# Expert tiles in same-expert pairs: one weight copy and 256-column products for a pair

## The chip, the core and the metric

The kernel runs on one core of a Trainium2 chip. The metric is the device time of one execution in microseconds (us). PE is TensorE (PEld its weight loads), DVE is VectorE, ACT is ScalarE, POOL is GpSimd, SP is the engine that issues most DMAs. All data is float32 unless said otherwise.

## What is computed

For 8192 tokens of width 256, a state-space block with a feed-forward part of 688 columns and, beside it, a mixture of 32 experts of which each token picks 8, all added to the input:

```python
xn = layernorm(x)
# "attn": u = rmsnorm(xn); h_t = lam * h_(t-1) + u @ B.T;  x1 = xn + h @ C.T + D_skip * u
#         x1 + (silu(z @ w1.T) * (z @ w3.T)) @ w2.T        with z = rmsnorm(x1)
# "ffn":  scores = sigmoid(xn @ gate_w.T); 4 of 8 groups, then the top 8 of 32 experts
g = silu(einsum('th,eih->tei', h, w_gate)); u = einsum('th,eih->tei', h, w_up)
routed = einsum('tei,ehi->th', g * u * combine[:, :, None], w_down)   # combine: 8 non-zeros of 32 per token
shared = silu(h @ sh_gate.T) * (h @ sh_up.T) @ sh_down.T
return x + attn + routed + shared
```

## The kernel before

The tokens are 64 tiles of 128, worked in 16 groups of four tiles, and for the experts in two halves of 32 tiles. The program has these stages, in each engine's own written order; semaphores alone tie the engines together.

- **Logits** (to about 80 us): all groups are normalised and multiplied by the router weights.
- **Dense groups 0 to 8** (about 80 to 545 us): `pe_group` runs eight steps of gate/up products (`gu_product`, L1170) and down products (`down_product`, L1187); ACT makes the gate (L610), DVE the product `h_tile` (L934) and, between the `h_tile`s, the routing. The order on DVE is fixed by `dve_group` and `route`: `r_bases` (L792 to L808) follows the last step of groups 0 and 3; `r_slot_table`, `r_weights` stand between the first and the second `h_tile` of groups 1 and 4 (halves 0 and 1), `r_tile_experts` (L831 to L839) between the second and the third. A product of PE may start once the `h_tile` two steps before it is made.
- **Slots.** Every (token, expert) choice gets a slot in the DRAM table `sorted_rows` of its half: `base` is the first slot of its expert, the expert's rows fill whole tiles of 128. A half has 288 tiles, enough for 256 full ones and one started tile for each of 32 experts. SP first fills the last 32 tiles with zero rows (L366), then, when the starts are known, writes one zero tile over each expert's last tile (L375, POOL L499). After that POOL scatters the rows with 256 indirect DMAs for each half (L508), back to back.
- **Expert stage** (about 549 to 1576 us): 288 pairs of tiles, 144 for each half. A pair is two neighbouring tiles, which may belong to two experts. For pair n:
  - SP loads the 256 rows into one of four buffers (`load_rows`, L422). It does so after the outputs of pair n - 4 are made and their store is issued (L444).
  - PE transposes them (`r_transpose`, L1243), ACT copies them out (`rT_copy`, L642).
  - DVE copies gate and up weights from the resident expert weights at an address from a register, one copy of 128x512 for each tile (`copy_weights`, L1020).
  - PE multiplies (`e_gu`, L1254): 8 products of 128 columns. Each float32 product shows as two MATMUL and two LDWEIGHTS records.
  - ACT makes the gate (L647), DVE the product (`e_hidden`, L1028), PE the down product (`e_down`, L1268), ACT and DVE scale one tile each (`e_out`, L657 and L1037).
  - PE's order is `e_gu(n)`, `r_transpose(n + 1)`, `e_down(n - 1)`. DVE's is `copy_weights(n + 1)`, `e_hidden(n)`, `e_out(n - 1)`.
  - From pair 150 on, in 32 of the pairs, DVE also sums the eight gathered results of a token tile of half 0 after its `e_out` (`combine`, L949 to L957); POOL gathers them (L519).
- **Dense groups 9 to 15** with the sums of half 1 (about 1576 to 1951 us).

The tile of a pair decides the weights through `te_u`, a table of the expert of each tile, made by counting how many experts' tile ends (`endt`) lie at or below the tile's number:

```python
do(tt(te_cmp, tile_f.unsqueeze(2).to_broadcast([P, TE_C, E]),
      endt.unsqueeze(1).to_broadcast([P, TE_C, E]), ALU.is_ge))
do(nc.vector.tensor_reduce(te_f, te_cmp, AX_X, ALU.add))
```

## Time and profile before

| | |
|---|---|
| median of 3 runs | 1950.06 us (1949.67 to 1950.9) |
| the profiled execution | 1952.9 us, its span 1951.2 us |
| busy share of the span | PE 91%, PEld 69%, DVE 53%, ACT 33%, POOL 54% |
| mean granted PE clock | 0.971 |
| expert stage, from the first to the last gate on ACT (L647) | 554.8 to 1576.7 us |

The busy share is a mean over stages with different limits, so each stage is read by itself. In the rows that follow, a number in brackets is the idle time of the engine before the instruction, with what ended it; "x16" merges 16 records, the time is from the first start to the last end.

### The profile page before, as it was taken

How to read it: one execution, taken by the hardware profiler on the slowest of the kernel's cores; microseconds unless marked ns; L12 is line 12 of the kernel's file. 1: busy time of each engine (PE TensorE's matmuls, PEld its weight loads, DVE VectorE, ACT ScalarE, POOL GpSimd, SP SyncE). 2: the span in 40 equal slices, each digit the busy share in tenths (PEclk: the TensorE clock that was granted, in tenths of full speed). 3: DMA queues.
4: the chain of work that ended last, by engine and by line, in shares of the span. 5: the costliest groups of instructions: out<-in, count | busy, mean ns of one | idle time of the engine just before them, and what ended most of it. 6: DMA issues, size and time to landing. Idle time of an engine off the chain costs nothing.

```text
span 1951.2 us, 30921 instructions
## 1 busy us (share of the span) xinstructions
PE 1771.2 (91%) x9896; PEld 1343.0 (69%) x9896; DVE 1037.7 (53%) x2464; ACT 653.4 (33%) x1349; POOL 1044.2 (54%) x1058
## 2 busy tenths in 40 slices
PE   6798898999989999999999888888988869999995
PEld 3454565666578888888988777777777756666663
DVE  6587455333234454444545555555656545556554
ACT  5621222222224444444444343333333422222220
POOL 0003777777777777730004645454544147777776
PEclk9899998999989999999999999999999979999997
DMA  6804334563778988875557877777777653333333
GB/s 209 255 15 145 137 125 180 177 245 123 268 232 278 283 275 278 278 229 170 173 171 221 250 238 228 228 232 219 230 231 225 202 169 114 116 110 102 105 105 105
DMA packets 262613, 374.53 MB, mean 192 GB/s; under 512 B 30916, under 2 KB 227640, under 8 KB 261688
## 3 DMA queue, kind: packets, MB, share of 16 engines
q1 hardware_dynamic: 212392, 227.51, 38.3%
q0 software_dynamic: 49920, 145.03, 22.7%
q8 instruction: 82, 1.34, 0.3%
q14 instruction: 75, 0.61, 0.1%
q10 hardware_dynamic: 144, 0.03, 0.0%
HBM read 189.47 MB, written 182.98 MB: 191 GB/s over the span
## 4 chain that ended last, share of the span: by engine, by line
PE 64%; DMA 16%; DVE 12%; issue 3%; SPq 2%; ACT 1%; DVEq 1%; POOL 1%; POOLq 0%; ACTq 0%
PE ps L1170 18%; DMA arena<-sorted_rows 15%; PE ps L1254 13%; PE ps L1187 10%; PE ps L1268 9%; PE ps L1243 5%; DVE arena L1037 2%; DVE xe L949 2%; PE ps L1152 1%; PE ps L1123 1%; PE ps L1090 1%; PE ps L1139 1%; DVE xe L950 1%; SPq L444 1%; PE ps L1162 1%
## 5 line engine op out<-in xcount | busy, mean ns | idle before, releaser
L519 POOL DMA_INDIRECT xe<-results,slots x512 | 523.0, 1022 | 568.5 <-DMA results<-arena 240.8
L1254 PE MATMUL ps<-arena 128*128 128x128 f32 x4608 | 588.4, 281 | 45.4 <-DVE arena L1020 44.5
L1254 PEld LDWEIGHTS ps<-arena 128*128 128x128 f32 x4608 | 538.7, 192 | 115.2 <-ACT arena L642 60.4
L508 POOL DMA_INDIRECT sorted_rows<-big,slots x256 | 258.1, 1008 | 84.3 <-issue 77.8
L1268 PE MATMUL ps<-big,arena 128*128 x1152 | 297.3, 381 | 0.3 <-DVE arena L1028 0.3
L508 POOL DMA_INDIRECT sorted_rows<-xe,slots x256 | 251.6, 983 | 78.1 <-issue 78.1
L1170 PE MATMUL ps<-arena,w 128*128 128x512 f32 x640 | 287.7, 592 | 0.0
L934 DVE TENSOR_TENSOR arena<-arena,ps 128x512 f32<-128x512 f32 (+1 forms) x128 | 88.0, 688 | 330.0 <-ACT arena L610 328.8
L1020 DVE COPY arena<-big 128x512 f32 x576 | 228.9, 439 | 63.6 <-issue 63.3
L610 ACT ACTIVATE arena<-ps 128x512 f32<-128x512 f32 (+1 forms) x128 | 76.3, 596 | 544.9 <-PE ps L1170 501.0
L647 ACT ACTIVATE arena<-ps 128x256 f32<-128x256 f32 x288 | 110.6, 384 | 426.1 <-PE ps L1254 426.1
L1037 DVE TENSOR_SCALAR arena<-ps,arena 128x256 f32<-128x256 f32 x288 | 139.1, 483 | 210.4 <-PE ps L1268 210.3
L1028 DVE TENSOR_TENSOR arena<-arena,ps 128x256 f32<-128x256 f32 x288 | 120.9, 420 | 200.8 <-ACT arena L647 200.7
L1243 PE MATMUL ps<-ident,arena 128*128 128x128 f32 x1152 | 179.5, 279 | 45.1 <-DMA arena<-sorted_rows 43.8
L1268 PEld LDWEIGHTS ps<-big,arena 128*128 128x128 f32 x1152 | 196.8, 191 | 15.6 <-issue 0.7
L1170 PEld LDWEIGHTS ps<-arena,w 128*128 128x128 f32 x640 | 121.6, 190 | 118.9 <-issue 114.8
L642 ACT ACTIVATE arena<-ps 128x512 f32<-128x512 f32 x288 | 172.0, 597 | 84.8 <-PE ps L1243 73.8
L1187 PE MATMUL ps<-w,arena 128*128 128x256 f32 (+1 forms) x768 | 186.2, 385 | 1.7 <-DVE arena L934 1.7
L1187 PEld LDWEIGHTS ps<-w,arena 128*128 128x128 f32 (+1 forms) x768 | 142.8, 191 | 50.7 <-issue 31.1
L1243 PEld LDWEIGHTS ps<-ident,arena 128*128 128x128 f32 x1152 | 130.9, 142 | 62.4 <-DMA arena<-sorted_rows 55.1
L657 ACT ACTIVATE arena<-ps,arena 128x256 f32<-128x256 f32 x288 | 136.6, 474 | 109.1 <-PE ps L1268 109.1
L1170 PE MATMUL ps<-arena,shgu 128*128 128x512 f32 x256 | 121.9, 632 | 7.0 <-DVEq L788 7.0
(160 smaller groups left out, 1204.9 us busy)
## 6 DMA issues: line engine op xcount, KB each, us to landing
arena<-sorted_rows SPq DMA_DIRECT2D x288, 288.0 KB
results<-arena SPq DMA_DIRECT2D x288, 256.0 KB, 2.7
big<-in_x SPq DMA_DIRECT2D x32, 512.0 KB, 4.4
sorted_rows<-big SPq DMA_DIRECT2D x2, 4608.0 KB, 23.8
xe<-results,slots POOLq DMA_INDIRECT x512, 3.1
out<-xe SPq DMA_DIRECT2D x64, 128.0 KB, 2.0
sorted_rows<-big SPq DMA_DIRECT2D x48, 144.0 KB, 1.8
big<-in_wexp SPq DMA_DIRECT2D x1, 5632.0 KB, 19.4
```

The lines of the kernel that those rows point to most:

```text
L508: pool.indirect_dma_start(out=sorted_rows[half], out_offset=bass.IndirectOffsetOnAxis(ap=slots[:, half * HT + t, k:k + 1], axis=0), in_=ro ...
L519: pool.indirect_dma_start(out=gathered_at[i % RING][:, k, :], out_offset=None, in_=results[half], in_offset=bass.IndirectOffsetOnAxis(ap=s ...
L642: nc.scalar.activation(rT[n % 2], ps[:, n % 2, :], ACT.Copy).then_inc(rT_ready, 1)
L657: nc.scalar.activation(ey[n % RING][:, 0, :], ps[:, 4 + 2 * (n % 2), 0:D], ACT.Copy, scale=rows[n % RING][:, 0, ds(e + D, 1)]).then_inc(ey ...
L1020: last = nc.vector.tensor_copy(wgu[n % 2][:, s, :], big[:, ds(at_w, 4 * INNER)])
L1028: tt(eh[n % 2], eg[n % 2], ps[:, 2 + n % 2, :].rearrange("p (s u i) -> p s u i", s=2, u=2)[:, :, 1, :], ALU.mult).then_inc(eh_ready, 1)
L1037: tsc(ey[n % RING][:, 1, :], ps[:, 5 + 2 * (n % 2), 0:D], rows[n % RING][:, 1, ds(e + D, 1)], None, ALU.mult).then_inc(ey_dve, 1)
L1170: last = mm(ps[:, 2 + 2 * (s % 2) + u, :], w[:, u, c, lo:lo + P], src[:, c, :], start=c == 0, stop=c == DC - 1)
L1187: last = mm(ps[:, 6 + t // 2, (t % 2) * D:(t % 2 + 1) * D], h[c % HR][at_p, t * P:(t + 1) * P], w, start=False, stop=s == CH - 1 and t % 2 ...
L1243: last = tp(ps[:, n % 2, j * P:(j + 1) * P], rows[n % RING][:, s, c * P:(c + 1) * P], ident[:, :])
L1254: last = mm(ps[:, 2 + n % 2, (2 * s + u) * P:(2 * s + u + 1) * P], wgu[n % 2][:, s, at_w:at_w + INNER], rT[n % 2][:, (2 * s + c) * P:(2 * ...
L1268: last = mm(ps[:, 4 + 2 * (n % 2) + s, 0:D], eh[n % 2][:, s, :], big[:, ds(at_w + 2 * D, D)], start=True, stop=True)
```

## The change

- Every expert's tiles are split into an even part (`two`, its tiles rounded down to an even count) and at most one odd tile (`odd`). The even parts of all experts come first in `sorted_rows`, the odd tiles of all experts after them, from tile `first_odd` on, which is 256 or the end of the even parts, whichever is larger. So the first `SAME` = 128 pairs of each half hold two tiles of one expert (or tiles that no row fills); the last 16 may hold two experts.
- In these 128 pairs `copy_weights` makes one copy and not two, and `e_gu` makes 4 products of 256 columns and not 8 of 128. The last 16 pairs are worked as before. The order of blocks in `rT` and in the PSUM bank changes so that the two tiles of a pair lie side by side.
- The routing gets more work on DVE: `r_bases` 30 instructions for 17, `r_slot_table` three passes over 128x1024, `r_tile_experts` 13 instructions for 6.
- The zero fill in front covers 64 tiles of each half and not 32, since only the first 224 (`USED`) are sure to be written.

```diff
--- before.py
+++ after.py
@@ -59,6 +59,10 @@
     PAIRS = NTILE // 2
     ALL = HALVES * PAIRS
     NSLOT = NTILE * P
+
+
+    SAME = HT * K // 2
+    USED = 2 * SAME - E
     SPAN = NSLOT + E * P
     TE_C = -(-NTILE // P)
     RING = 4
@@ -149,6 +153,10 @@
         max8 = scratch(2 * 8 * K).rearrange("p (b t k) -> p b t k", b=2, k=K)
         top_slots = scratch(HT * K)
         ne, ntf, endt, base, nt_f, ones_e, full_f, full, unused_f, unused_i = (scratch(E) for _ in range(10))
+
+        two_f, two, odd, end_odd, apart, cut, first_odd, te_odd, te_late = (logits[:, k * E:(k + 1) * E] for k in range(9))
+        two_u = two_f.bitcast(U32)
+        first_odd, te_odd, te_late = first_odd[:, 0:1], te_odd[:, 0:TE_C], te_late[:, 0:TE_C]
         nt_u, full_u, unused_u = nt_f.bitcast(U32), full_f.bitcast(U32), unused_i.bitcast(U32)
         in_part = nt_f
         den = scratch(HT)
@@ -310,6 +318,10 @@
 
             return part_late[g % 3] if g in LATE else part_early[g % 2]
 
+        def one_expert(n):
+
+            return n % PAIRS < SAME
+
         def pair_rows(of_halves, n):
 
             at_row = n % PAIRS * 2 * P
@@ -363,9 +375,9 @@
 
             sp.wait_ge(routing_consts_made, 1)
             for half in range(HALVES):
-                sp.dma_start(sorted_rows[half][HT * K * P:NSLOT, :]
+                sp.dma_start(sorted_rows[half][USED * P:NSLOT, :]
                              .rearrange("(t p) w -> p t w", p=P),
-                             pad_row.unsqueeze(1).to_broadcast([P, E, ROW])).then_inc(padded[half], 16)
+                             pad_row.unsqueeze(1).to_broadcast([P, NTILE - USED, ROW])).then_inc(padded[half], 16)
 
             def store_padding(half, es):
                 sp.wait_ge(starts_ready, half + 1)
@@ -645,7 +657,7 @@
 
                 act.wait_ge(egu_ready, n + 1)
                 nc.scalar.activation(
-                    eg[n % 2], ps[:, 2 + n % 2, :].rearrange("p (s u i) -> p s u i", s=2, u=2)[:, :, 0, :], ACT.Silu
+                    eg[n % 2], ps[:, 2 + n % 2, 0:2 * P].rearrange("p (s i) -> p s i", s=2), ACT.Silu
                 ).then_inc(eg_ready, 1)
 
             def e_out(n):
@@ -796,18 +808,36 @@
                 nc.vector.memset(ones_e, 1.0)
                 nc.vector.tensor_copy(unused_f, unused_u)
                 nc.vector.tensor_copy(full, full_u)
+                tsc(two_u, nt_u, 1, None, ALU.logical_shift_right)
                 do(nc.vector.tensor_copy(ntf, nt_u))
-                do(nc.vector.tensor_tensor_scan(endt, ones_e, ntf, 0.0, ALU.mult, ALU.add))
-                do(tt(base, endt, ntf, ALU.subtract))
+                do(nc.vector.tensor_copy(two, two_u))
                 tt(in_part, ntf, full, ALU.subtract)
-                do(tt(full, full, base, ALU.add))
+                do(tsc(two, two, 2.0, None, ALU.mult))
+                tt(odd, ntf, two, ALU.subtract)
+                do(nc.vector.tensor_tensor_scan(endt, ones_e, two, 0.0, ALU.mult, ALU.add))
+                do(nc.vector.tensor_tensor_scan(end_odd, ones_e, odd, 0.0, ALU.mult, ALU.add))
+                tsc(first_odd, endt[:, E - 1:E], float(2 * SAME), None, ALU.max)
+                tt(base, endt, two, ALU.subtract)
+                do(tsc(cut, two, float(P), None, ALU.mult))
+                do(tsc(end_odd, end_odd, first_odd, None, ALU.add))
+                do(tt(apart, end_odd, odd, ALU.subtract))
+                tt(full, full, base, ALU.add)
+                do(tt(apart, apart, endt, ALU.subtract))
+                do(tt(odd, odd, apart, ALU.mult))
+                do(tt(full, full, odd, ALU.add))
                 do(tt(full, full, unused_f, ALU.subtract))
                 do(tt(full, full, in_part, ALU.mult))
+                tsc(base, base, float(P), 1.0, ALU.mult, ALU.add)
+                tsc(apart, apart, float(P), None, ALU.mult)
                 do(tt(full, full, unused_f, ALU.add))
-                do(tsc(base, base, float(P), 1.0, ALU.mult, ALU.add))
                 tsc(pad_starts[half], full, float(P), None, ALU.mult).then_inc(starts_ready, 1)
 
             def r_slot_table(half):
+
+                by_expert, past = (a.rearrange("p (e t) -> p e t", t=HT) for a in (work, wt))
+                do(tt(past, by_expert, cut.unsqueeze(2).to_broadcast([P, E, HT]), ALU.is_ge))
+                do(tt(past, past, apart.unsqueeze(2).to_broadcast([P, E, HT]), ALU.mult))
+                do(tt(work, work, wt, ALU.add))
                 do(tt(te(slot_t).rearrange("p t e -> p e t"), work.rearrange("p (e t) -> p e t", t=HT),
                       base.unsqueeze(2).to_broadcast([P, E, HT]), ALU.add))
                 do(tt(slot_t, slot_t, sel, ALU.mult))
@@ -832,7 +862,15 @@
                 do(tt(te_cmp, tile_f.unsqueeze(2).to_broadcast([P, TE_C, E]),
                       endt.unsqueeze(1).to_broadcast([P, TE_C, E]), ALU.is_ge))
                 do(nc.vector.tensor_reduce(te_f, te_cmp, AX_X, ALU.add))
-                do(tsc(te_f, te_f, float(E - 1), None, ALU.min))
+                do(tt(te_cmp, tile_f.unsqueeze(2).to_broadcast([P, TE_C, E]),
+                      end_odd.unsqueeze(1).to_broadcast([P, TE_C, E]), ALU.is_ge))
+                tsc(te_late, tile_f, first_odd, None, ALU.is_ge)
+                tsc(te_f, te_f, float(E - 1), None, ALU.min)
+                do(nc.vector.tensor_reduce(te_odd, te_cmp, AX_X, ALU.add))
+                do(tsc(te_odd, te_odd, float(E - 1), None, ALU.min))
+                do(tt(te_odd, te_odd, te_f, ALU.subtract))
+                do(tt(te_odd, te_odd, te_late, ALU.mult))
+                do(tt(te_f, te_f, te_odd, ALU.add))
                 if half:
                     dve.wait_ge(te_stored[half - 1], 16)
                 tsc(te_u[:, 0, :], te_f, float(WEXP), None, ALU.mult)
@@ -1015,7 +1053,7 @@
 
                 if n >= 2:
                     dve.wait_ge(egu_ready, n - 1)
-                for s in range(2):
+                for s in range(1 if one_expert(n) else 2):
                     at_w = dve.snap(offsets[n // 2 % 3][2 * (n % 2) + s], min_val=0, max_val=(E - 1) * WEXP)
                     last = nc.vector.tensor_copy(wgu[n % 2][:, s, :], big[:, ds(at_w, 4 * INNER)])
                 last.then_inc(wgu_ready, 1)
@@ -1025,7 +1063,7 @@
                 dve.wait_ge(eg_ready, n + 1)
                 if n >= 2:
                     dve.wait_ge(ey_ready, n - 1)
-                tt(eh[n % 2], eg[n % 2], ps[:, 2 + n % 2, :].rearrange("p (s u i) -> p s u i", s=2, u=2)[:, :, 1, :],
+                tt(eh[n % 2], eg[n % 2], ps[:, 2 + n % 2, 2 * P:].rearrange("p (s i) -> p s i", s=2),
                    ALU.mult).then_inc(eh_ready, 1)
 
             def e_out(n):
@@ -1239,7 +1277,7 @@
                 pe.wait_ge(rows_loaded[n % RING], 16 * (n // RING + 1))
                 for s in range(2):
                     for c in range(DC):
-                        j = 2 * s + c
+                        j = 2 * c + s
                         last = tp(ps[:, n % 2, j * P:(j + 1) * P], rows[n % RING][:, s, c * P:(c + 1) * P], ident[:, :])
                 last.then_inc(rposed, 1)
 
@@ -1247,13 +1285,14 @@
 
                 pe.wait_ge(rT_ready, n + 1)
                 pe.wait_ge(wgu_ready, n + 1)
-                for s in range(2):
+                of_s = [(0, 2)] if one_expert(n) else [(0, 1), (1, 2)]
+                for s, end in of_s:
                     for u in range(2):
                         for c in range(DC):
                             at_w = (2 * c + u) * INNER
-                            last = mm(ps[:, 2 + n % 2, (2 * s + u) * P:(2 * s + u + 1) * P],
+                            last = mm(ps[:, 2 + n % 2, (2 * u + s) * P:(2 * u + end) * P],
                                       wgu[n % 2][:, s, at_w:at_w + INNER],
-                                      rT[n % 2][:, (2 * s + c) * P:(2 * s + c + 1) * P],
+                                      rT[n % 2][:, (2 * c + s) * P:(2 * c + end) * P],
                                       start=c == 0, stop=c == DC - 1)
                 last.then_inc(egu_ready, 1)
 
```

The order of PE in the expert stage. Before, from a pair in the middle on: the products of a pair (L1254), the transposes of the next (L1243), the down products of the one before (L1268), the register work between them.

```order
L1254 MATMUL ps<-arena 128x128 x8
L1243 MATMUL ps<-ident,arena 128x128 x4
L1267 ISA
L1268 MATMUL ps<-big,arena 128x256
L1267 ISA
L1268 MATMUL ps<-big,arena 128x256
L1235 TENSOR_LOAD te_row
L1254 MATMUL ps<-arena 128x128 x8
L1243 MATMUL ps<-ident,arena 128x128 x4
```

The same place in the changed kernel, where L1293 is `e_gu`, L1281 `r_transpose` and L1307 `e_down`:

```order
L1293 MATMUL ps<-arena 128x256 x4
L1281 MATMUL ps<-ident,arena 128x128 x4
L1306 ISA
L1307 MATMUL ps<-big,arena 128x256
L1306 ISA
L1307 MATMUL ps<-big,arena 128x256
L1273 TENSOR_LOAD te_row
L1293 MATMUL ps<-arena 128x256 x4
L1281 MATMUL ps<-ident,arena 128x128 x4
```

Eight products of 128 columns became four of 256; nothing else moved.

The order of DVE in the expert stage: before, from the scaled output of one pair (L1037) over the two weight copies (L1020) to the hidden product (L1028) and the next output.

```order
L1037 TENSOR_SCALAR arena<-ps,arena 128x256
L1019 ISA
L1020 COPY arena<-big 128x512
L1019 ISA
L1020 COPY arena<-big 128x512
L1028 TENSOR_TENSOR arena<-arena,ps 128x256
L1037 ISA
L1037 TENSOR_SCALAR arena<-ps,arena 128x256
```

The changed kernel, from the same instruction (L1075 is `e_out`, L1058 the copy, L1066 `e_hidden`):

```order
L1075 TENSOR_SCALAR arena<-ps,arena 128x256
L1057 ISA
L1058 COPY arena<-big 128x512
L1066 TENSOR_TENSOR arena<-arena,ps 128x256
L1075 ISA
L1075 TENSOR_SCALAR arena<-ps,arena 128x256
```

One copy, with the register instruction ahead of it, is gone from each of these pairs.

The order of DVE in group 1, before: the end of `r_bases`, the first `h_tile` (L934), `r_slot_table` (L811 to L817) and the start of `r_weights`.

```order
L807 TENSOR_SCALAR big<-big 128x32
L808 TENSOR_SCALAR big<-big 128x32
L934 TENSOR_TENSOR arena<-arena,ps 128x512
L811 TENSOR_TENSOR big<-big 128x32x32
L813 TENSOR_TENSOR big<-big 128x1024
L815 MAX big<-big 128x8 x32
L817 TENSOR_SCALAR slots<-big 128x256
L821 TENSOR_TENSOR big<-big 128x1024
```

The changed kernel there (L972 is `h_tile`, L841 to L847 what L811 to L817 were):

```order
L833 TENSOR_SCALAR big<-big 128x32
L972 TENSOR_TENSOR arena<-arena,ps 128x512
L838 TENSOR_TENSOR big<-big 128x1024
L839 TENSOR_TENSOR big<-big 128x1024
L840 TENSOR_TENSOR big<-big 128x1024
L841 TENSOR_TENSOR big<-big 128x32x32
L843 TENSOR_TENSOR big<-big 128x1024
L845 MAX big<-big 128x8 x32
L847 TENSOR_SCALAR slots<-big 128x256
```

Three passes over 128x1024 (L838 to L840) now stand between the first `h_tile` and the slot table. Ahead of it, `r_bases` has 13 instructions more.

## Rows read from the trace of the kernel before

**Rows 1.** The page: busy us (share of the span) xinstructions.
```profile
PE 1771.2 (91%) x9896; PEld 1343.0 (69%) x9896; DVE 1037.7 (53%) x2464; ACT 653.4 (33%) x1349; POOL 1044.2 (54%) x1058
```

**Rows 2.** Windows: length, busy us by engine, granted PE clock, DMA share, GB/s.
```profile
650.00:700.00 50.00, 47.80 (x356) 42.97 (x355) 24.59 (x58) 21.83 (x45) 38.17 (x39) 1.00 0.90 280
...
100.00:120.00 20.00, 19.10 (x77) 11.83 (x76) 17.28 (x54) 3.48 (x6) 0.00 (x0) 1.00 0.01 1
```

**Rows 3.** Timeline of a quiet stretch, all engines: start us, us, engine, line, operation.
```profile
900.60 0.47 SPq L422 DMA_DIRECT2D arena<-sorted_rows  x1
...
902.47 1.86 PEld L1254 LDWEIGHTS ps<-arena 128*128 128x128 f32 x16 [0.22 <-ACT arena L642]
902.48 2.04 PE L1254 MATMUL ps<-arena 128*128 128x128 f32 x16
...
904.36 0.60 PE L1243 MATMUL ps<-ident,arena 128*128 128x128 f32 x4
...
904.79 1.03 PE L1268 MATMUL ps<-big,arena 128*128 x4
...
904.99 0.60 ACT L642 ACTIVATE arena<-ps 128x512 f32<-128x512 f32 x1
...
905.66 2.04 PE L1254 MATMUL ps<-arena 128*128 128x128 f32 x16
```

**Rows 4.** The chain that ended last, 0 to 700 us: start us, us, what.
```profile
520.74 1.73 PE ps L1187 x8
522.46 3.43 PE ps L1170 x8
...
573.31 1.87 PE ps L1254 x16
```

**Rows 5.** Waits of 540 to 1010 us, then of 1010 to 1580 us: us, times, longest.
```profile
PEld ps L1243 <- DMA arena<-sorted_rows: 24.0, 29, 1.9
...
PE ps L1254 <- DVE arena L1020: 43.8, 32, 2.1
...
PEld ps L1243 <- DMA arena<-sorted_rows: 31.2, 55, 2.5
```

**Rows 6.** Timeline around one sum of gathered results, 1160 to 1190 us.
```profile
1163.10 0.76 DVE L1020 COPY arena<-big 128x512 f32 x2 [0.45 <-issue]
...
1164.01 2.02 PE L1254 MATMUL ps<-arena 128*128 128x128 f32 x16 [1.61 <-DVE arena L1020]
```

**Rows 7.** DVE in the routing of half 0, timeline.
```profile
156.90 0.19 DVE L801 TENSOR_TENSOR big<-big 128x32 f32<-128x32 f32 x1
...
157.12 0.19 DVE L802 TENSOR_TENSOR big<-big 128x32 f32<-128x32 f32 x1
157.23 0.18 DVE L803 TENSOR_TENSOR big<-big 128x32 f32<-128x32 f32 x1
...
165.82 1.22 DVE L821 TENSOR_TENSOR big<-big 128x1024 f32<-128x1024 f32 x1
```

**Rows 8.** DVE's product that opens group 4, timeline of 290 to 345 us.
```profile
317.92 0.69 DVE L934 TENSOR_TENSOR arena<-arena,ps 128x512 f32<-128x512 f32 x1 [0.96 <-ACT arena L610]
```

**Rows 9.** PE after stalls in groups 1 and 4, timelines.
```profile
171.34 1.99 PE L1187 MATMUL ps<-shd,arena 128*128 128x256 f32 x8 [1.70 <-DVE arena L934]
...
310.69 10.00 PE L1170 MATMUL ps<-arena,shgu 128*128 128x512 f32 x16 [3.50 <-DVEq L788]
...
330.63 3.42 PE L1187 MATMUL ps<-shd,arena 128*128 128x256 f32 x8 [1.75 <-DVE arena L934]
```

**Rows 10.** SP's queue, timeline; then two rows of the DMA view (KB, us to landing).
```profile
68.95 10.88 SPq L366 DMA_DIRECT2D sorted_rows<-big  x2
...
504.74 24.59 SPq L388 DMA_DIRECT2D big<-in_wexp  x5
...
sorted_rows<-big SPq DMA_DIRECT2D x2, 4608.0 KB, 23.8
...
big<-in_wexp SPq DMA_DIRECT2D x4, 1152.0 KB, 15.0
```

## The prediction

> **What bounds the kernel now.** I read the page first, then the busy times by stretch, then the timeline of one pair, the chain and the waits of the expert stage, and last the routing in groups 1 and 4. PE is busy 91% of the span [rows 1], so a change that shortens PE's work can pay. The windows show a second limit: with the scatter running beside the pairs the DMA share is 0.90 [rows 2].
>
> The timeline of a quiet stretch shows the rhythm of a pair [rows 3]. `e_gu` starts at 902.48, the transposes of the next pair at 904.36: 1.88 us. They take 0.43 until the down products at 904.79. ACT starts to copy the transposes out at 904.99, needs 0.60, and the next `e_gu` starts at 905.66. The interval is 3.18 us. It is a ring of PE and ACT: `e_gu` (1.88), then 1.30 for transposes, latency and copy, in which the down products fit. Whatever `e_gu` loses, the interval loses, until something else is late.
>
> The next thing late is the row load. The load issued at 900.60 is for the transposes at 904.36 [rows 3], so it may take 3.76 us. 288 intervals of 3.18 would be 916 us, but the stage takes about 1022. The waits say what ends the rest: weight loads of transposes waited for row loads 29 times in the first half and 55 times in the second, 55 us in all, and `e_gu` waited 32 times, 43.8 us, for DVE's weight copies [rows 5]. These 32 are the sums of gathered results: DVE runs L949 to L957, then two copies, 0.76 us, and `e_gu` starts when they end [rows 6].
>
> **The products.** The chain has 1.87 us for the 16 records of `e_gu`, 0.117 each, and 1.73 for eight records of 256 columns of L1187, 0.216 each [rows 4]. The new `e_gu` has eight records of 256 columns, so it takes 1.73: 0.15 less than the 1.88 of the timeline. Half the weight loads go, but their time was hidden: 16 loads run for 1.86 us beside the 2.04 us of the products [rows 3]. With 2 x 128 such pairs the sum is 256 x 0.15 = **38.4 us less** if nothing else waits.
>
> The Trainium skill (TensorE: Matmul & The Clock Gate, Part 3, "The mechanism") says that a weight load overlaps products in flight only when it goes to another row group. By it the eight removed loads would give their whole time back, and the sum would be several times larger. This trace does not agree: loads and products of full height overlap in it.
>
> **The weight copies.** In a quiet pair the removed copy buys nothing, since PE waits for ACT there. Behind a sum it does. Two copies take 0.76 us [rows 6]; the second is worth 0.34. From one `e_gu` over the sum to the `e_gu` after next the path loses 0.15 (the first `e_gu`) and 0.34, where two free intervals lose 0.30. That is 0.19 more for some 28 of the 32 sums (8 of 9 pairs have one copy): **5 us less**.
>
> **What the row loads take back.** The load for a pair must land before transposes that stand one interval and one `e_gu` after the `e_gu` during which it is issued. Each becomes 0.15 shorter, so the allowance falls from 3.76 to 3.46 us. A load that was late before is 0.30 later against PE now. With the 84 late loads [rows 5] that is 84 x 0.30 = **25 us back**. Loads that took between 3.46 and 3.76 become late too; how many the rows do not tell. Against that, a late load gives the next two more time, and one that was late behind a long sum is counted too high. I set both to cancel. From below: had every loaded row been early, nothing would come back; from above: were all 288 late, 86 us would, more than there is to lose. I stay at 84, the count itself. The expert stage so gains 38.4 + 5 - 25 = 18 us.
>
> **The routing.** On DVE, a small step that waits for the one before comes 0.22 us after it (156.90 to 157.12), one that doesn't 0.11 (157.12 to 157.23), and a pass over 128x1024 takes 1.22, with the same 0.03 of waiting 1.25 [rows 7]. `r_bases` has 13 instructions more, six of them in the chain of waits: 6 x 0.22 + 7 x 0.11 = 2.1 us. `r_slot_table` has three passes more: 3.75 us. `r_tile_experts` has seven more: about 1.4 us. All stand between DVE's `h_tile`s, for which PE waits. In half 0 PE sat idle 1.70 us before the down product at 171.34, until the second `h_tile` of group 1 came [rows 9]: nothing hides more work ahead of it, so 2.1 + 3.75, less some 0.1 that I allow for DVE's own idle time, is **5.7 us** more. In half 1 DVE was idle 0.96 us before the first `h_tile` [rows 8], which takes part of `r_bases`; PE waits there too (1.75 us, [rows 9]), and **4.9 us** more is left. The tile experts come after the second `h_tile`, beside a gate/up product of 3.4 us, and cost nothing on PE; without that cover they would cost 1.4 each.
>
> These stalls also cost clock. After 3.50 us of stall the 16 products of L1170 took 10.00 us, where the chain has 3.43 for eight at full clock [rows 4], 6.9 for 16: 3.1 lost, the clock at 1.2 GHz and not 2.4. After 1.75 us in group 4 the eight products of L1187 took 3.42 for 1.9 (1.5 lost); after 1.70 us in group 1 they lost nothing, 1.99 [rows 9]. The new stalls are 7.4 and 6.7 us. I expect each to lose 2.5 us; group 4 already pays 1.5. So **3.5 us** more; the bounds are 0 and 2 x 3.1 = 6.2. Routing costs 5.7 + 4.9 + 3.5 = 14.1 us, between 10 and 17.
>
> **What costs nothing.** The larger zero fill: two DMAs of 4.6 MB land in 23.8 us [rows 10], now twice that, from 69 to some 130 us at worst, with nearly no other DMA in the 20 us looked at (share 0.01 [rows 2]) and SP not needed before the zero tiles that follow `r_bases`, past 157 us [rows 7]. Would it reach that far, each us beyond would delay the scatter, which has slack: the last weights are issued by 529.3 and take 15.0 [rows 10], while the expert stage starts at 549 now and about 14 later then. The scatter itself starts about 2 us later (`r_bases`). So some 12 us of the busy stretch no longer lie beside pairs: **1 us less**, at the 24 us of waits in its 300.
>
> **The sum.** -18 + 14.1 - 1 = -5 us. Against its own profiled execution (span 1951.2, 1952.9 with what lies around it) that is 1946 for the span; the median of the runs is 1950.06, so I forecast **1945 us**. Under 0.2% (3.9 us) is about what a measurement can't tell from no change.
>
> **The rivals.**
> - *As forecast*, 0.60. Its own range is 1937 to 1953: routing 10 to 17, expert stage 12 to 23. Of it faster 0.38, same 0.20, slower 0.02.
> - *The row loads become the pace* and eat the gain, 0.22, slower. In the stretches with scatter or gather beside them (share 0.90 [rows 2]) the usual load may take nearly the allowance. The price: with N late loads the stage gains 43.4 - 0.30 N, and routing costs 13.1 net, so from N = 101 on nothing is left. With 120 late loads it is 43.4 - 36 = 7.4, and the time 1950 - 7.4 + 13.1 = 1956. For it speaks that 84 are late already; against it that load and store together take much less than an interval in the quiet stretch.
> - *The late loads are set by other traffic and come no later against the shorter interval*, 0.12, faster. Then 25 us don't come back: 1950 - 43 + 13 = 1920; with half of them back 1932.
> - *Weight loads were on the path after all* (the skill's rule), 0.02, faster. A pair's eight loads at 0.117 each would give 0.94, but loads of at least 3.2 us allow only 0.28 an interval: 256 x 0.28 = 72 less, 13 more: about 1890.
> - *Nothing measurable*, because gains and costs cancel, beyond what the forecast holds: 0.04.
>
> The range leaves out the hidden loads' far end and the weight loads, and reaches to the slower rival: 1933 to 1958. Faster 0.38 + 0.12 + 0.02 = 0.52, same 0.24, slower 0.24.
>
> **What would show it.** In the profile after: `e_gu` as 8 records from start to the transposes 1.73 us; a quiet interval of 3.03; one copy of 0.42 in 256 pairs; more than 84 waits of the transposes' weight loads for row loads, and more time in them than 55 us; waits of `e_gu` for DVE near 1.1 us each; PE idle about 7.4 us in group 1 and 6.7 in group 4, followed by 1.2 GHz; the first gate of the expert stage some 13 us later. The prediction is wrong if the stage shortens by over 25 us (loads hidden), or by under 10 (loads the pace), or if the stalls in groups 1 and 4 grow by clearly other than 5.7 and 4.9.

## The result, and the profile after

The changed kernel takes 1938.3 us (median of 7 runs, 1933.61 to 1943.54); the kernel before took 1948.0 us in the 7 runs beside it (1942.17 to 1950.9). The ratio is 0.9957, with a 95% interval from 0.994 to 0.9975: 9.7 us by the medians, and the interval lies clear of 1. The profiled executions differ by as much, 1951.2 and 1941.5 us of span. The change is half a per cent: a real gain, and a small one.

The page of the kernel after, its line of busy times (as [rows 1]) and its line for the zero fill (as in [rows 10]; KB, us to landing):

```profile
PE 1766.2 (91%) x7848; PEld 1254.0 (65%) x7848; DVE 958.6 (49%) x2254; ACT 653.6 (34%) x1349; POOL 1035.7 (53%) x1058
...
sorted_rows<-big SPq DMA_DIRECT2D x2, 9216.0 KB, 45.7
```

PE has 2048 records fewer and is busy only 5.0 us less. DVE has 79 us less to do. These two differences are the change's size on the engines; what they are worth stands in the timeline. The 5.0 us are the difference of two things, which the experiments below take apart: with the new routing alone (e1) PE is busy 1778.4 us, 7.2 more than before, and with wider products beside it (e3) 1761.9, 16.5 less than that.

A quiet pair of the kernel after, timeline of all engines (the stretch of [rows 3]):

```profile
901.13 1.59 PEld L1293 LDWEIGHTS ps<-arena 128*128 128x128 f32 x8 [0.22 <-ACT arena L654]
901.15 1.98 PE L1293 MATMUL ps<-arena 128*128 128x256 f32 x8
...
901.87 0.42 DVE L1058 COPY arena<-big 128x512 f32 x1
...
902.97 0.60 PE L1281 MATMUL ps<-ident,arena 128*128 128x128 f32 x4
...
903.40 1.03 PE L1307 MATMUL ps<-big,arena 128*128 x4
...
903.60 0.60 ACT L654 ACTIVATE arena<-ps 128x512 f32<-128x512 f32 x1
904.25 1.59 PEld L1293 LDWEIGHTS ps<-arena 128*128 128x128 f32 x8 [0.22 <-ACT arena L654]
904.27 1.98 PE L1293 MATMUL ps<-arena 128*128 128x256 f32 x8
```

`e_gu` runs from 901.15 to the transposes at 902.97, 1.82 us, where it took 1.88; the next one starts 3.12 us after it, where it was 3.18. The ring of PE and ACT is the same and 0.06 us shorter.

The waits of the kernel after, 545 to 1015 us, then 1015 to 1580 us (us in total, times, longest), as [rows 5]:

```profile
PEld ps L1281 <- DMA arena<-sorted_rows: 30.8, 58, 1.4
PE ps L1281 <- DMA arena<-sorted_rows: 16.8, 23, 6.2
...
PEld ps L1281 <- DMA arena<-sorted_rows: 53.0, 71, 3.0
...
PE ps L1293 <- DVE arena L1058: 29.6, 29, 1.6
...
PE ps L1281 <- DMA arena<-sorted_rows: 26.2, 43, 2.6
```

The weight loads of the transposes wait longer for rows, 129 times and 83.7 us, but the transposes themselves 66 times and 43.0 us. The kernel before, over 545 to 1580 us in one:

```profile
PEld ps L1243 <- DMA arena<-sorted_rows: 55.1, 84, 2.5
...
PE ps L1254 <- DVE arena L1020: 44.5, 33, 2.1
PE ps L1243 <- DMA arena<-sorted_rows: 43.8, 62, 5.8
```

The wait for copies is down from 44.5 us (33 times) to 29.6 (29). PE itself waited for row loads no longer than before (43.8 and 43.0).

Neither of the two row waits is the delay itself. The records of products overlap, so the row of PE hides the start of each wait: in the quiet pairs the transposes' first record comes 0.11 us behind the start of the last 128-column record, 0.22 behind that of the last 256-column record, while those records last 0.28 and 0.38. The weight load, in turn, runs ahead of its product, and further ahead in the change (902.75 against 902.97) than before (904.25 against 904.36), so its wait starts sooner. Counted from start to start, as what each of the 287 transposes comes later than those 0.11 or 0.22 us, if more than 0.02, the traces give (e1 to e11 are the experiments below; e5, e6 and e11 have the expert work of the kernel before):

| kernel | transposes late | us in all |
|---|---|---|
| before, e11, e6, e5 | 93, 94, 88, 97 | 53.4, 51.5, 47.3, 46.9 |
| e1 layout only | 100 | 49.0 |
| e2 copy only | 91 | 51.9 |
| e3 products only | 103 | 49.8 |
| the change | 111 | 54.6 |
| e9, e10 half rows | 39, 23 | 18.1, 14.5 |

Row loads made PE late by 53.4 us before and by 54.6 after. The 55.1 us and 84 times of the weight loads' row were near the truth for the kernel before; for the change the same row says 29 us too much.

The routing of half 0, PE's timeline in group 1 and DVE's new passes (as [rows 7, 9]):

```profile
166.34 1.89 PE L1225 MATMUL ps<-shd,arena 128*128 128x256 f32 x8
...
180.00 3.78 PE L1225 MATMUL ps<-shd,arena 128*128 128x256 f32 x8 [6.61 <-DVE arena L972]
183.58 4.00 PE L1208 MATMUL ps<-arena,w 128*128 128x512 f32 x8
...
164.20 1.22 DVE L838 TENSOR_TENSOR big<-big 128x1024 f32<-128x1024 f32 x1
165.45 1.23 DVE L839 TENSOR_TENSOR big<-big 128x1024 f32<-128x1024 f32 x1
166.71 1.23 DVE L840 TENSOR_TENSOR big<-big 128x1024 f32<-128x1024 f32 x1
...
179.26 0.69 DVE L972 TENSOR_TENSOR arena<-arena,ps 128x512 f32<-128x512 f32 x1 [0.22 <-DVE big L856]
```

PE sat idle 6.61 us for the second `h_tile`, and in group 4 6.64 us before 346.93; before the change it was 1.70 and 1.75 us. The clock then fell, as the windows show (length, busy us by engine, granted PE clock, DMA share, GB/s):

```profile
166.40:168.00 1.60, 1.60 (x9) 1.42 (x8) 1.53 (x3) 0.80 (x2) 0.74 (x2) 1.00 0.78 256
173.50:180.00 6.50, 0.00 (x0) 0.00 (x0) 6.07 (x17) 0.00 (x0) 2.74 (x5) 0.81 0.72 241
180.00:183.60 3.60, 3.60 (x9) 2.85 (x10) 3.07 (x15) 0.00 (x0) 1.62 (x3) 0.50 0.73 244
183.60:187.40 3.80, 3.80 (x9) 1.56 (x8) 0.10 (x1) 0.00 (x0) 1.08 (x2) 0.90 0.76 217
```

Eight records that took 1.89 us at a granted clock of 1.00 (2.4 GHz) took 3.78 behind the stall, at 0.50 (1.2 GHz). The gates of the expert stage run from 572.3 to 1566.9 us, before from 554.8 to 1576.7: the stage starts 17.5 us later and is 994.6 us long instead of 1021.9.

### The profile page after: what moved, and what is told of

It is laid out like the page before. It is cut to its first block, busy times and chain, and to the rows that moved or that the text cites. A ratio compares the mean times of both kernels' runs of the same rounds, so it can differ in the third digit from the quotient of the medians.

```text
span 1941.5 us, 26359 instructions
## 1 busy us (share of the span) xinstructions
PE 1766.2 (91%) x7848; PEld 1254.0 (65%) x7848; DVE 958.6 (49%) x2254; ACT 653.6 (34%) x1349; POOL 1035.7 (53%) x1058
## 4 chain that ended last, share of the span: by engine, by line
PE 65%; DMA 15%; DVE 12%; issue 3%; SPq 2%; ACT 1%; DVEq 1%; POOL 1%; POOLq 0%; ACTq 0%
PE ps L1208 18%; PE ps L1293 14%; DMA arena<-sorted_rows 14%; PE ps L1225 11%; PE ps L1307 9%; PE ps L1281 6%; DVE arena L1075 2%; PE ps L1161 2%; PE ps L1190 1%; DVE xe L987 1%; PE ps L1177 1%; PE ps L1200 1%; SPq L456 1%; PE ps L1128 1%; DMA big<-in_x 1%
## 5 line engine op out<-in xcount | busy, mean ns | idle before, releaser
L531 POOL DMA_INDIRECT xe<-results,slots x512 | 516.8, 1009 | 562.8 <-DMA results<-arena 244.2
L1293 PE MATMUL ps<-arena 128*128 128x256 f32 (+1 forms) x2560 | 573.7, 369 | 31.2 <-DVE arena L1058 29.6
L1293 PEld LDWEIGHTS ps<-arena 128*128 128x128 f32 x2560 | 429.4, 191 | 140.8 <-ACT arena L654 74.2
L520 POOL DMA_INDIRECT sorted_rows<-big,slots x256 | 259.4, 1013 | 83.7 <-issue 77.7
L1307 PE MATMUL ps<-big,arena 128*128 x1152 | 297.3, 381 | 0.3 <-DVE arena L1066 0.3
L622 ACT ACTIVATE arena<-ps 128x512 f32<-128x512 f32 (+1 forms) x128 | 76.3, 596 | 559.9 <-PE ps L1208 516.0
L1066 DVE TENSOR_TENSOR arena<-arena,ps 128x256 f32<-128x256 f32 x288 | 121.1, 421 | 268.9 <-ACT arena L659 268.9
L972 DVE TENSOR_TENSOR arena<-arena,ps 128x512 f32<-128x512 f32 (+1 forms) x128 | 88.0, 688 | 329.9 <-ACT arena L622 328.8
L1075 DVE TENSOR_SCALAR arena<-ps,arena 128x256 f32<-128x256 f32 x288 | 139.2, 483 | 207.3 <-PE ps L1307 207.1
L1281 PE MATMUL ps<-ident,arena 128*128 128x128 f32 x1152 | 180.7, 280 | 44.4 <-DMA arena<-sorted_rows 43.0
L1307 PEld LDWEIGHTS ps<-big,arena 128*128 128x128 f32 x1152 | 196.8, 191 | 15.6 <-issue 0.7
L1281 PEld LDWEIGHTS ps<-ident,arena 128*128 128x128 f32 x1152 | 133.5, 142 | 103.9 <-DMA arena<-sorted_rows 83.7
L1225 PE MATMUL ps<-w,arena 128*128 128x256 f32 (+1 forms) x768 | 186.4, 386 | 1.7 <-DVE arena L972 1.7
L1225 PEld LDWEIGHTS ps<-w,arena 128*128 128x128 f32 (+1 forms) x768 | 142.9, 191 | 50.8 <-issue 31.3
L1058 DVE COPY arena<-big 128x512 f32 x320 | 135.6, 433 | 64.7 <-issue 64.7
## 6 DMA issues: line engine op xcount, KB each, us to landing
sorted_rows<-big SPq DMA_DIRECT2D x2, 9216.0 KB, 45.7
```

Of the source, the lines that this page charges most:

```text
L520: pool.indirect_dma_start(out=sorted_rows[half], out_offset=bass.IndirectOffsetOnAxis(ap=slots[:, half * HT + t, k:k + 1], axis=0), in_=ro ...
L531: pool.indirect_dma_start(out=gathered_at[i % RING][:, k, :], out_offset=None, in_=results[half], in_offset=bass.IndirectOffsetOnAxis(ap=s ...
L1058: last = nc.vector.tensor_copy(wgu[n % 2][:, s, :], big[:, ds(at_w, 4 * INNER)])
L1066: tt(eh[n % 2], eg[n % 2], ps[:, 2 + n % 2, 2 * P:].rearrange("p (s i) -> p s i", s=2), ALU.mult).then_inc(eh_ready, 1)
L1075: tsc(ey[n % RING][:, 1, :], ps[:, 5 + 2 * (n % 2), 0:D], rows[n % RING][:, 1, ds(e + D, 1)], None, ALU.mult).then_inc(ey_dve, 1)
L1225: last = mm(ps[:, 6 + t // 2, (t % 2) * D:(t % 2 + 1) * D], h[c % HR][at_p, t * P:(t + 1) * P], w, start=False, stop=s == CH - 1 and t % 2 ...
```

## The experiments

"Stage" is the time from the first to the last gate of the expert stage in the profiled execution.

| kernel | median us | ratio to before, 95% | first gate | stage |
|---|---|---|---|---|
| before (7 runs) | 1948.0 | | 554.8 | 1021.9 |
| the change | 1938.3 | 0.9957 [0.994, 0.9975] | 572.3 | 994.6 |
| e1 layout only | 1957.19 | 1.0049 [1.0032, 1.0067] | 572.1 | 1012.6 |
| e2 copy only | 1950.56 | 1.0015 [0.9997, 1.0034] | 568.0 | 1005.8 |
| e3 products only | 1945.09 | 0.9987 [0.9969, 1.0004] | 569.8 | 1001.4 |
| e4 spread | 1930.76 | 0.9911 [0.9881, 0.9941] | 559.9 | 992.8 |
| e5 passes only | 1958.36 | 1.0067 [1.0045, 1.0088] | 569.5 | 1009.0 |
| e6 fill only | 1944.52 | 0.9986 [0.9964, 1.0007] | 554.2 | 1013.3 |
| e7 copy ahead | 1925.05 | 0.991 [0.9874, 0.9945] | 569.4 | 975.2 |
| e8 spread and ahead | 1907.39 | 0.9793 [0.9767, 0.9819] | 549.7 | 989.3 |
| e9 half rows | 1900.97 | 0.977 [0.9737, 0.9803] | 568.5 | 955.4 |
| e10 half rows, layout | 1918.83 | 0.9863 [0.9832, 0.9895] | 567.5 | 973.6 |
| e11 before again (1 run) | 1947.79 | | 556.0 | 1016.3 |

The kernel before had medians of 1947.21 beside e1 to e4, 1947.39 beside e5 to e8, and 1949.22 beside e9 to e11. A kernel's runs spread over 2 to 12.5 us, so a difference of two medians is good to some 4 us, and one with e4, e7 or e8, of which there are few runs, to some 6 to 8 (by drawing the runs anew). The profiled execution is one of them and not the median one: e7's is its fastest, e8's its slowest.

**e1, layout only.** Pairs, routing and fill of the change, but two copies and 128-column products everywhere.

```
-                for s in range(1 if one_expert(n) else 2):
+                for s in range(2):
...
-                of_s = [(0, 2)] if one_expert(n) else [(0, 1), (1, 2)]
+                of_s = [(0, 1), (1, 2)]
```

> The changed kernel with its routing, tile order and larger zero fill, but every pair worked as before the change (two weight copies, 128-column products). Theory A (the routing costs what the first gate of the expert stage shows, some 14 us once the 3 us that lie ahead of group 1 are taken off; the order of the tiles is worth nothing in itself): 12 to 16 us slower than before, expert stage 1017 to 1026 us from the first to the last gate. Rival (the new order of the tiles makes the stage itself shorter, for example through the row loads or stores): under 10 us slower, stage 1005 to 1015 us.

It is 10.0 us slower than before. That is what the new order of tiles, its routing and its fill cost together. Both this and the stage of 1012.6 us lie where the rival stood, which has the tile order make the stage shorter; e5 and e11 were run for that.

**e2, copy only.** One copy for a shared pair, products of 128 columns.

```
-                of_s = [(0, 2)] if one_expert(n) else [(0, 1), (1, 2)]
+                of_s = [(0, 1), (1, 2)]
...
-                                      wgu[n % 2][:, s, at_w:at_w + INNER],
+                                      wgu[n % 2][:, 0 if one_expert(n) else s, at_w:at_w + INNER],
```

> The changed kernel with one weight copy in the first 128 pairs of a half, but 128-column products (8 for a pair, both tiles from the one copy). Theory A (a copy matters only behind a sum of gathered results, 0.34 us each for 28 sums): 10 us faster than the kernel with the layout alone, quiet interval still 3.18 us, waits of e_gu for weight copies near 34 us in all. Rival (the copies also slow down something else, row loads or POOL): 15 us or more faster than the layout alone.

The waits of `e_gu` for copies fell from 39.2 us in e1 to 29.2 (30 times each), by more than expected, but the median fell by 6.6 us only, where 10 were expected. The transposes are late by 2.9 us more than in e1 (51.9 and 49.0), which is most of what is missing, though kernels with the same expert work differ by more than that. The rival, 15 us or more, did not come.

**e3, products only.** 256-column products, but the copy is made twice.

```
-                for s in range(1 if one_expert(n) else 2):
+                for s in range(2):
```

> The changed kernel with 256-column products in the first 128 pairs of a half, but two weight copies (the second is not read). Theory A (e_gu is 0.06 us shorter and not 0.15, since its first weight load stays exposed, and row loads take nothing back): 256 x 0.06 = 15 us faster than the layout alone. Rival (the prediction's, where the row loads take part of it back): a gain of 10 us or less, with the time waited for row loads up by 5 us or more against the layout alone.

The median is 12.1 us below e1's (drawing the runs anew puts it between 9 and 16). The transposes are late by 0.8 us more than in e1, where the rival wanted 5 more. The two parts add up: 6.6 + 12.1 = 18.7, and the change is 18.9 below e1. The timeline of e3, PE, has the same `e_gu` as the change:

```profile
901.94 1.98 PE L1293 MATMUL ps<-arena 128*128 128x256 f32 x8
905.05 1.98 PE L1293 MATMUL ps<-arena 128*128 128x256 f32 x8
```

3.11 us from one to the next, 0.07 less than [rows 3]. 256 such pairs make 15 to 18 us, of which 12.1 arrived. The rest may lie in the copies: behind the sums, where `e_gu` waits for DVE, a shorter `e_gu` gives nothing, and its waits for copies are 43.0 us against 39.2 in e1. That is argued; kernels with e1's expert work have 38.3 to 44.5.

**e4, spread.** The change with the routing's work for DVE in four steps behind the four `h_tile`s of the group, instead of two.

```
                     if g == after and s == 0:
+                        r_apart()
+                    if g == after and s == 1:
                         r_slot_table(half)
+                    if g == after and s == 2:
                         r_weights(half)
-                    if g == after and s == 1:
+                    if g == after and s == 3:
                         r_tile_experts(half)
```

`r_apart` holds the three new passes, taken out of `r_slot_table`.

> The changed kernel with DVE's routing pieces of groups 1 and 4 spread over four gaps between hidden products (the three new passes, the slot table, the weights, the tile experts) and not over two. Theory A (the two PE stalls of 6.6 us and the cold clock behind them are pure loss and have cover): 14 to 20 us faster than the changed kernel, first gate of the expert stage at 553 to 560 us. Rival (the pieces then delay scan and x1 of the next group, so that the stall only moves): within 5 us of the changed kernel.

Its median is 7.5 us below the change's, about half of what was expected and above the rival's 5. The first gate comes at 559.9, as expected. The stall became smaller and went elsewhere (PE's timeline of group 1; the half-clock products follow):

```profile
177.94 1.06 PE L1189 MATMUL ps<-ident,arena 128*64 128x128 f32 x4 [2.36 <-DVE arena L934]
178.79 3.12 PE L1230 MATMUL ps<-w,arena 128*128 128x256 f32 x8
```

L934 is `bu_scale` of the next group, which stands behind the routing step in DVE's queue. PE waits 2.36 us here and 1.94 at 340.59, in place of 6.61 and 6.64, but the clock still falls, to 0.50 in 178.0 to 180.5. Most of the idle time is gone and the slow products are not. So the rival had a part in it: the stall shrank and moved.

**e5, passes only.** The kernel before, with DVE instructions of the same number and nearly the same shapes added in `r_bases`, `r_slot_table` and `r_tile_experts` (seven, not shown) that leave the tile order as it was.

```
+                spare = logits[:, 0:13 * E].rearrange("p (k e) -> p k e", e=E)
+                for k in range(6):
+                    do(tt(spare[:, k, :], ntf, full, ALU.subtract))
+                for k in range(6, 13):
+                    tt(spare[:, k, :], ntf, full, ALU.subtract)
...
             def r_slot_table(half):
+                by_expert, past = (a.rearrange("p (e t) -> p e t", t=HT) for a in (work, wt))
+                do(tt(past, by_expert, base.unsqueeze(2).to_broadcast([P, E, HT]), ALU.is_ge))
+                do(tt(past, past, base.unsqueeze(2).to_broadcast([P, E, HT]), ALU.mult))
+                do(tt(wt, work, wt, ALU.add))
...
```

> The kernel before with the added DVE work of the routing alone: 13 small steps more in r_bases (six of them waited for), three passes over 128x1024 ahead of the slot table, seven small steps in the tile experts; their results go nowhere, the tile order and the zero fill are those of before. Theory A (the routing's DVE work is the whole cost of the layout, and the 9 us by which the expert stage of the layout kernel was shorter come from its later start against the scatter, or from run to run): 8 to 13 us slower than before, first gate of the expert stage at 566 to 573 us, stage 1008 to 1018 us. Rival B (the new tile order shortens the stage): the stage stays at 1019 to 1025 us and the kernel is 16 us or more slower.

11.0 us slower than before, as e1 (10.0), with the same two stalls: PE waits 6.65 us before 177.37 and 6.38 before 343.98 (in e1 6.67 before 180.05). Its stage, 1009.0, is as short as e1's without the new order of tiles, so the rival is out. e1's cost is these DVE instructions; what the order of the tiles is worth beside them is within the 4 us that two medians leave open.

**e6, fill only.** The kernel before with the zero fill of the change.

```
-                sp.dma_start(sorted_rows[half][HT * K * P:NSLOT, :]
+                sp.dma_start(sorted_rows[half][(HT * K - E) * P:NSLOT, :]
                              .rearrange("(t p) w -> p t w", p=P),
-                             pad_row.unsqueeze(1).to_broadcast([P, E, ROW])).then_inc(padded[half], 16)
+                             pad_row.unsqueeze(1).to_broadcast([P, 2 * E, ROW])).then_inc(padded[half], 16)
```

> The kernel before with the zero fill of 64 tiles for each half and not 32, nothing else. Theory A (the fill lies where hardly any other DMA runs): within 3 us of before, expert stage within 5 us of 1022. Rival (its writes, 9 MB more, delay PE or the first zero tiles): 5 us or more slower, with a later first gate of the expert stage.

The two DMAs land in 45.6 us instead of 23.8, and the time is that of before (2.9 us less, the interval holds 1). The stage, 1013.3 us, is shorter than the 1017 to 1027 expected.

**e7, copy ahead.** The change, with DVE making the copies of the pair after next ahead of a sum of gathered results.

```
-                if n + 1 < ALL:
+                if n + 1 < ALL and not (n >= 1 and combine_after(n - 1)):
...
+                if combine_after(n) and n + 2 < ALL:
+                    if n % 2 == 0:
+                        load_tables(n + 2)
+                    copy_weights(n + 2)
                 for i in combine_after(n):
```

> The changed kernel, where in the 32 pairs with a sum of gathered results DVE makes the weight copy of the pair after next ahead of the sum and not behind it. Theory A (the 29.6 us that e_gu waits for copies behind sums can be saved, but the scaled output of the next pair then waits for the sum, and its row load with it): 8 to 20 us faster than the changed kernel, waits of e_gu for copies under 3 us, waits for row loads up by 8 to 20 us. Rival (the row loads take all of it): within 4 us of the changed kernel.

`e_gu` no longer waits for a copy at all, and the median is 13 us below the change. Much of the rest of the 29.6 us went to the next thing late (waits of e7, 545 to 1580 us):

```profile
PE ps L1285 <- DMA arena<-sorted_rows: 55.3, 75, 6.0
```

12.3 us more than in the change; from start to start the transposes are late by 68.7 us, 14.1 more. Its timeline shows where such a wait comes from:

```profile
1156.87 1.21 DVE L987 TENSOR_TENSOR xe<-xe 128x1024 f32<-128x1024 f32 x1
...
1159.97 0.48 DVE L1075 TENSOR_SCALAR arena<-ps,arena 128x256 f32<-128x256 f32 x1
...
1160.92 0.47 SPq L434 DMA_DIRECT2D arena<-sorted_rows  x1
...
1161.87 1.98 PE L1297 MATMUL ps<-arena 128*128 128x256 f32 x8
...
1166.17 0.66 PE L1285 MATMUL ps<-ident,arena 128*128 128x128 f32 x4 [2.32 <-DMA arena<-sorted_rows]
```

The sum of gathered results (from 1156.87) now stands behind the copy but still ahead of the scaled output (L1075), so the store of the outputs and the row load behind it are issued late, at 1160.92. The transposes could have started at 1163.69, 1.82 us after the `e_gu` ahead of them: 2.77 us after the issue, where no row load of e7 landed in less than 2.9. This one took 5.2, and the transposes waited. That is the mechanism of theory A.

**e8, spread and ahead.** e4 and e7 together, with `bu_scale` and `scan` of the next group ahead of the routing step.

```
...
                     h_tile(g, s)
+                    if more and s == 2:
+                        bu_scale(g + 1)
+                    if more and s == 3:
+                        scan(g + 1)
                     if g < FIRST:
                         route(g, s)
                     elif s % 2 == 1:
                         combine((g - 1) * GT + s // 2)
-                    if more and s == 2:
-                        bu_scale(g + 1)
-                    if more and s == 3:
-                        scan(g + 1)
...
```

> The copies ahead of the sums together with the routing spread over four gaps, and the two small steps that the next group's chain waits for (bu_scale and the scan) put ahead of the routing pieces. If both causes are real and lie apart in time, the gains add: 16 to 30 us faster than the changed kernel, 1909 to 1923 us. If they draw on the same slack: no more than the better of the two alone.

PE has no stall left in the stretch in which the change had 6.61 us (windows of e8):

```profile
173.50:180.00 6.50, 6.50 (x24) 3.72 (x22) 6.01 (x12) 0.60 (x1) 3.04 (x6) 1.00 0.70 236
180.00:183.60 3.60, 3.60 (x16) 2.56 (x15) 3.18 (x12) 0.60 (x1) 1.08 (x2) 1.00 0.63 196
```

The first gate comes at 549.7, earlier than before the change. This kernel is 31 us faster than the change and 40 us faster than before, and the fastest of those that compute everything. e4 and e7 alone are 7.5 and 13.3 us below the change, 20.8 together; the other 10 us would be those of `bu_scale` and `scan`, which no run moved alone. Its waits for row loads are 60.9 us (73 times): they would be the next thing to work at. What these edits give to the kernel before was not run.

**e9 and e10, half rows.** The change (e9) and e1 (e10), whose row loads bring one tile of the two from the fifth pair on.

```
-                sp.dma_start(rows[n % RING], pair_rows(sorted_rows, n)).then_inc(rows_loaded[n % RING], 16)
+                k = 2 if n < RING else 1
+                sp.dma_start(rows[n % RING][:, 0:k, :], pair_rows(sorted_rows, n)[:, 0:k, :]).then_inc(rows_loaded[n % RING], 16)
```

> The changed kernel, where from the fifth pair on a row load brings the rows of the pair's first tile only (144 KB and not 288); the second tile is worked on what lies in the buffer, so the output lacks those rows. Theory A (late row loads cost some 40 us of PE time and hide part of what the change gains): waits of PE for row loads fall from 43 us to under 8, the kernel is 30 to 45 us faster than the changed kernel, and 22 to 28 us faster than the same cut of the layout kernel, against 19 with whole loads. Rival (the row loads take nothing of the gain): the distance to the same cut of the layout kernel stays at 19 us or less.

> The same cut of the row loads in the kernel with the layout alone (two copies, 128-column products). Expected in both theories: waits of PE for row loads under 8 us, quiet interval 3.18 us, 25 to 40 us faster than the layout kernel with whole loads. What tells the theories apart is its distance to the cut of the changed kernel: 22 to 28 us (A) or 19 us or less (rival).

The distance between the two is 17.9 us; with whole loads it is 18.9. Were the loads eating a part of the gain, the distance would have grown when they were halved, to 22 to 28 us. It did not; four runs each leave it between 16 and 21. Waits of e9 and of e10, 545 to 1580 us:

```profile
PE ps L1282 <- DMA arena<-sorted_rows: 18.0, 24, 5.8
```

```profile
PE ps L1282 <- DMA arena<-sorted_rows: 16.8, 16, 5.9
```

They had been expected to fall below 8 us and did not; but they are 25 and 22 us less than with whole loads, and from start to start the transposes are late by 36.5 and 34.5 us less. Halving the loads gives 37 to 38 us in both kernels, so the row loads do cost time, and nearly all of it is that lateness; they cost it alike with the change and without.

**e11, before again.** The kernel before, unchanged, for a second profiled execution.

> The kernel before once more, to see how far its profile repeats. If the 1022 us of its expert stage are ordinary, the stage is again at 1018 to 1025 us, and the 1009 to 1013 us of three kernels with the same expert stage need a cause. If they were one execution's bad luck in the row loads, the stage is at 1008 to 1016 us.

Its stage is 1016.3 us, between the two ranges expected, against 1021.9 of the first; e6, with the same expert work, has 1013.3. A stage's length from one profile is so good to about 5 us either way, and the first profile of before stood at the long end.

## Why the prediction was right, and where it was not

The forecast of 1945, 5 us less, had the right sign, and 1938.3 lies inside its range. But the sum came out near because two wrong terms nearly cancelled, which is luck: products and what row loads take back were -38.4 + 25 = -13.4 us by forecast, and -12.1 by e3, with neither term right. One of the forecast's own signs of being wrong came, too: the stage shortened by 27.3 us, over 25, in the two profiles set side by side. Against e11's it is 21.7.

| term | forecast us | measured us | from |
|---|---|---|---|
| products | -38.4 | -12.1 | e3 against e1 |
| row loads take back | +25 | held in the -12.1; lateness +0.8 | e3 against e1; e9, e10 |
| copies | -5 | -6.6 | e2 against e1 |
| routing and overlap | +14.1 - 1 | +10.0 | e1 against before |
| sum | -5 | -8.7; the change itself -9.7 | |

**The products: mis-sized.** That `e_gu` shortens, and the interval by the same, is right. The step that failed is "so it takes 1.73: 0.15 less". The row for eight records of 256 columns, L1187 in [rows 4], has a product ahead of it, while `e_gu` starts behind a wait for ACT (0.22 us in the weight loads' row of [rows 3]), and a first record there is spaced wider. PE's records one by one, the kernel after and then the kernel before:

```profile
901.15 0.47 PE L1293 MATMUL ps<-arena 128*128 128x256 f32 x1
...
901.45 0.59 PE L1293 MATMUL ps<-arena 128*128 128x256 f32 x2
```

```profile
902.48 0.36 PE L1254 MATMUL ps<-arena 128*128 128x128 f32 x1
```

The first record of after starts at 901.15, the second at 901.45: 0.30 apart. The other seven follow at 0.216 each, as in the 0.86 for four of L1307. So `e_gu` is 0.30 + 7 x 0.216 = 1.81, which is what the chain has:

```profile
901.31 1.81 PE ps L1293 x8
903.57 0.86 PE ps L1307 x4
904.43 1.81 PE ps L1293 x8
```

Before, the second record started at 902.68, 0.20 behind the first, and 0.20 + 15 x 0.112 = 1.88. The 0.09 that the first record has more than the others is in both, and I had it in one of them only: 0.117 for each of 16 records contained it, 0.216 did not. The true saving is 0.06 to 0.07. The rows could have told: L1225 with products ahead of it took 1.89, and the eight of L1187 in [rows 9], behind a stall of 1.70, took 1.99, which I read as nothing lost. That the extra 0.09 is a first weight load that no product covers is argued from the row of loads that starts 0.02 ahead of the products; no run took it apart.

The Trainium skill (TensorE: Matmul & The Clock Gate, "Wait — 56ns, not 53.3ns?") gives N / 2.4 GHz + 2.5 ns from start to start. The spacings measured here, 0.112 and 0.216, are near twice that for 128 and for 256 columns, as if each record were two passes. Read so, a wider product saves only the 2.5 ns of 16 passes, an estimate of 0.04 us for a pair and 10 us for 256: closer to the 12.1 measured than my 38.4.

**Weight loads on the path: right that not.** Eight loads fewer gave no more than the 0.06, where a load on the path was priced at 0.117 each. The Trainium skill's rule that a load overlaps only with another row group (same page, Part 3, "The mechanism") does not hold in this trace, as the prediction had it: 1.59 us of loads lie beside 1.98 us of products.

**What the row loads take back: wrong.** The step that failed is that a late load "is 0.30 later against PE now", so "84 x 0.30 = 25 us back". The count was fair: 93 transposes came late before. But they did not come later against the shorter interval. With the true 0.06 the same formula gives 84 x 0.12 = 10 us, and e3, which has the shorter `e_gu` and nothing else, is late by 0.8 us more than e1. The sign that the forecast named, more waits in the weight loads' row than 84 and 55 us, came true (129 and 83.7) for another reason: that row starts counting sooner. e9 and e10 leave the gain as it was. So the rival "set by other traffic" is borne out at this small step; how large a step it would hold for, no run shows. For the copies it may not hold: where e7 takes 29.6 us of copies out of the path, transposes are late by 14.1 more, and where e2 takes out 10.0, by 2.9 more. The change is late by 5.6 us more than e1 (54.6 and 49.0), but kernels with the same expert work lie between 46.9 and 53.4, so a few us of it stay open. The claim that row loads are next in line is right.

**The copies: right.** 29.6 us in 29 waits is 1.02 each, against 1.1 forecast; 6.6 us came where 5 were forecast.

**The routing: right.** The stalls are 6.61 and 6.64 us, where 7.4 and 6.7 were forecast. Both are followed by 1.2 GHz: 3.78 in place of 1.89 and 4.00 in place of 3.60 are 2.3 us lost in group 1, forecast 2.5. The first gate comes 17.5 us later; 3.1 of these lie ahead of group 1, in code that did not change, where a half-clock stretch was longer. Of the other 14.4, forecast 14.1, PE's timelines account for 13.5. From the first product of group 1 to the down product behind its stall it is 24.29 us, before 18.75: 5.5 us more, forecast 5.7. In group 4 the stall is 4.9 longer, as forecast. Behind the stalls 2.2 and 0.9 us more than before go to the clock, forecast 3.5 together. The eight kernels with the new routing's DVE work, unspread, have their first gates at 567.5 to 572.3, the three with the old at 554.2 to 556.0: 14.6 apart in the mean. But e1 and e5 are only 10.0 and 11.0 us slower in all: their stages, 1012.6 and 1009.0, are shorter than the 1013 to 1022 of the kernels with the old routing. I had allowed 1 us for that overlap. Why it is more like 4 to 7 stays open; it is about as much as two profiles of one kernel differ.

**The fill: right.** It takes 45.7 us and costs nothing (e6).

## What to carry to other kernels

A price per instruction must be taken where the engine was in the same state: here behind a wait, where the first record costs 0.09 us more, and more than half of the 0.15 us was not there. Two rows can tell of the same wait for a DMA, and both be wrong: that of the weight loads, which run ahead of their products, says too much, that of the products, whose records overlap, too little (83.7 and 43.0 us for 54.6). Starts against starts tell the delay. When preparatory work costs more than expected, look at what stands behind it in its queue: cutting it into four steps, and taking `bu_scale`, `scan` and the copies out from behind such work, gave 31 us, three times what the change itself gave.

## What the runs showed of the hardware

- Half the product and weight load records, for the same columns, gave PE 0.06 us of 1.88: columns set the time, and instructions were nearly free.
- The length of a stall alone does not tell whether the clock falls. Stalls of 6.61 and 2.36 us were followed by eight records in 3.78 and 3.12 us in place of 1.89, and stalls of 1.94 and 1.75 us by 2.99 and 3.42, while one of 1.70 us was followed by 1.99. At its lowest the granted clock was 0.50, 1.2 GHz.
- The issue of a row load on SP's queue took 0.47 us in the median of the change's 288, and up to 2.4. The one of 1.61 us at 1163.15 in e7 made no transposes wait; the wait beside it was for the load issued ahead, in 0.47 us, which took 5.2 us to land.
- The first record of `e_gu`, behind a wait, was followed by the second 0.20 us later (128 columns) or 0.30 (256), where the others stood 0.11 and 0.22 apart.
- The same expert stage took 1013.3, 1016.3 and 1021.9 us in three profiled executions, so a part's worth is better read from medians than from one pair of traces.
